# Head of a fused embedding, attention and feed-forward block: load order, first normalisation on ScalarE, one product moved

### What is the reference?

```python
h = concatenate([patches(x) @ W_tok, txt], axis=1)   # 8 x (64 image + 128 text) tokens, 256 wide
xn = layernorm(h)
def branch(w, gamma, beta):                           # for v, k, q
    y = xn @ w.T
    y = (y - mean over tokens) * rsqrt(var over tokens + 1e-5) * gamma + beta
    return sigmoid(4 * (y - 1))
att = heads(q * k) * scale @ (heads(v).T @ heads(v))  # 16 heads
h = h + att @ Wp.T + bp
h = h + (layernorm(gelu(layernorm(h) @ sign_up.T)) * ln_w + ln_b) @ sign_down.T
# sign_*: weights rounded to -1, 0, 1 by their mean absolute value
```

### What does the change do?

- The embedding chunks are loaded one place earlier against the text: chunks 0, 1, 2, text 0, chunk 3, text 1, chunk 4, `squares` (the identity of the transposes), chunk 5.
- The first text group is normalised by ScalarE as scale times h plus an offset; GpSimd makes the offset from the negated mean. VectorE no longer does it.
- TensorE runs five chunks before the first transposes and the sixth behind them, and the first value product ahead of the second transposes. Two products take their low parts last, with waits for each part.

```diff
--- before.py
+++ after.py
@@ -231,6 +231,8 @@
         norm_rstd, _, _ = place("norm_rstd", [P, 2, TILES])
         norm_minus_mean, _, _ = place("norm_minus_mean", [P, TILES])
         norm_offset, _, _ = place("norm_offset", [P, TILES])
+        text_minus_mean, _, _ = place("text_minus_mean", [P, GROUP_TILES])
+        text_offset, _, _ = place("text_offset", [P, GROUP_TILES])
         bn_stats, _, _ = place("bn_stats", [P, 3 * DIM_CHUNKS, GROUPS * 6])
         bn_moments, _, _ = place("bn_moments", [P, 3 * DIM_CHUNKS, 2])
         bn_var, _, _ = place("bn_var", [P, 3 * DIM_CHUNKS])
@@ -303,7 +305,8 @@
         pool_constants = sem("pool_constants")
         norm_stat, norm_moment = sem("norm_stat"), sem("norm_moment")
         norm_var_ready, norm_rstd_ready = sem("norm_var_ready"), sem("norm_rstd_ready")
-        xn_ready, xn2_ready = sem("xn_ready"), [sem(f"xn2_ready_p{pair}") for pair in range(PAIRS)]
+        text_minus_mean_ready, text_offset_ready = sem("text_minus_mean_ready"), sem("text_offset_ready")
+        xn_ready, xn2_ready = [sem(f"xn_ready_n{n}") for n in range(GROUPS)], [sem(f"xn2_ready_p{pair}") for pair in range(PAIRS)]
         minus_mean_ready, offset_ready = sem("minus_mean_ready"), sem("offset_ready")
         xT_hi_ready, xT_lo_ready = sem("xT_hi_ready"), sem("xT_lo_ready")
         bn_constants = sem("bn_constants")
@@ -388,12 +391,12 @@
 
             load_embed(0)
             load_embed(1)
+            load_embed(2)
             load_text(0)
-            load_embed(2)
+            load_embed(3)
             load_text(1)
-            load_embed(3)
+            load_embed(4)
             sp.dma_start(squares[:, :], squares_in).then_inc(identity_loaded, 16)
-            load_embed(4)
             load_embed(5)
             sp.dma_start(w_qkv[:, :, 0:DIM], w_qkv_in[:, :, 0:DIM]).then_inc(w_v_loaded, 16)
             sp.dma_start(w_qkv[:, :, DIM:3 * DIM], w_qkv_in[:, :, DIM:3 * DIM]).then_inc(w_kq_loaded, 16)
@@ -442,7 +445,7 @@
                 bank = claim(what)
                 for i, t in enumerate(tiles_of(group)):
                     if k == 0:
-                        pe.wait_ge(xn_ready, GROUP_TILES * order.index(group) + i + 1)
+                        pe.wait_ge(xn_ready[order.index(group)], i + 1)
                     last = pe.transpose(bank[:, P * i:P * (i + 1)], xn[:, t, P * k:P * (k + 1)], identity)
                 last.then_inc(bank_full[BANK[what]], 1)
 
@@ -457,6 +460,24 @@
                         at = 2 * P * k + P * i
                         last = pe.transpose(bank[:, at:at + P], xn[:, t0 + i, P * k:P * (k + 1)], identity)
                 last.then_inc(bank_full[BANK[("x2T", pair)]], 1)
+
+            def qkv_lows_last(m, c, group, n):
+
+                what = ("qkv", m, c, group)
+                bank = claim(what)
+                e = slice(DIM * m + P * c, DIM * m + P * (c + 1))
+                pe.wait_ge(w_qkv_hi_ready, m + 1)
+                for k in range(DIM_CHUNKS):
+                    pe.wait_ge(xT_hi_ready, DIM_CHUNKS * n + k + 1)
+                    pe.matmul(bank, w_qkv_hi[:, k, e], xnT_hi[:, k, cols(group)], start=(k == 0), stop=False)
+                pe.wait_ge(w_qkv_lo_ready, m + 1)
+                for k in range(DIM_CHUNKS):
+                    pe.matmul(bank, w_qkv_lo[:, k, e], xnT_hi[:, k, cols(group)], start=False, stop=False)
+                for k in range(DIM_CHUNKS):
+                    pe.wait_ge(xT_lo_ready, DIM_CHUNKS * n + k + 1)
+                    last = pe.matmul(bank, w_qkv_hi[:, k, e], xnT_lo[:, k, cols(group)], start=False,
+                                     stop=(k == DIM_CHUNKS - 1))
+                last.then_inc(bank_full[BANK[what]], 1)
 
             def qkv(m, c, group, lows_ready=None):
                 what = ("qkv", m, c, group)
@@ -604,19 +625,15 @@
                     transpose_xn(k, group)
 
             first, second, image = order
-            for f in range(4):
+            for f in range(5):
                 embed_chunk(f)
             pe.wait_ge(identity_loaded, 16)
             xnT_group(first)
-            embed_chunk(4)
             embed_chunk(5)
+            qkv_lows_last(V, 0, first, 0)
             xnT_group(second)
-            pe.wait_ge(w_qkv_lo_ready, 1)
-            pe.wait_ge(xT_lo_ready, 2)
-            qkv(V, 0, first)
             qkv(V, 1, first)
-            pe.wait_ge(xT_lo_ready, 4)
-            qkv(V, 0, second)
+            qkv_lows_last(V, 0, second, 1)
             xnT_group(image)
             qkv(V, 1, second)
             qkv(V, 0, image, lows_ready=DIM_CHUNKS * 2)
@@ -784,6 +801,11 @@
             first, second, image = order
             act.preload_act_table(ACT.Sigmoid)
 
+            act.wait_ge(text_loaded[0], 16)
+            act.wait_ge(text_offset_ready, 1)
+            for i, t in enumerate(tiles_of(first)):
+                act.activation(xn[:, t, :], h[:, t, :], ACT.Identity, bias=text_offset[:, i:i + 1],
+                               scale=norm_rstd[:, 0, t:t + 1]).then_inc(xn_ready[0], 1)
             act.wait_ge(w_v_loaded, 16)
             w_hi(V)
             for k in range(DIM_CHUNKS):
@@ -935,14 +957,23 @@
                     pool.wait_ge(row_term_ready, n + 1)
                     pool.tensor_tensor(h[:, t, :], h[:, t, :], row_term[:, :], ALU.add).then_inc(h2_complete, 1)
 
-            norm_rsqrt(1, 1)
-            norm_rsqrt(2, 2)
-            norm_rsqrt(3, 0)
+            first, second, image = order
+            ts = slice(GROUP_TILES * first, GROUP_TILES * (first + 1))
+            pool.wait_ge(norm_moment, GROUP_TILES)
+            pool.tensor_scalar(text_minus_mean[:, :], norm_moments[:, 0, ts, 0], -1.0, None, ALU.mult)\
+                .then_inc(text_minus_mean_ready, 1)
+            norm_rsqrt(1, first)
+            pool.wait_ge(text_minus_mean_ready, 1)
+            pool.wait_ge(norm_rstd_ready, 1)
+            pool.tensor_tensor(text_offset[:, :], text_minus_mean[:, :], norm_rstd[:, 0, ts], ALU.mult)\
+                .then_inc(text_offset_ready, 1)
+            norm_rsqrt(2, second)
+            norm_rsqrt(3, image)
             bn_rsqrt(0)
             bn_rsqrt(1)
             pool.wait_ge(proj_bias_loaded, 16)
-            pool.wait_ge(xn_ready, TILES)
-            first, second, image = order
+            for n in range(GROUPS):
+                pool.wait_ge(xn_ready[n], GROUP_TILES)
             add_bias(range(0, 4))
             bn_rsqrt(qkv_index(K, 0))
             pool.wait_ge(bn_ready, qkv_index(K, 0) + 1)
@@ -993,7 +1024,7 @@
                 dve.wait_ge(norm_rstd_ready, n + 1)
                 for t in tiles_of(group):
                     dve.tensor_scalar(xn[:, t, :], h[:, t, :], norm_moments[:, 0, t, 0:1],
-                                      norm_rstd[:, 0, t:t + 1], ALU.subtract, ALU.mult).then_inc(xn_ready, 1)
+                                      norm_rstd[:, 0, t:t + 1], ALU.subtract, ALU.mult).then_inc(xn_ready[n], 1)
 
             def w_lo(m):
                 e = slice(DIM * m, DIM * (m + 1))
@@ -1126,7 +1157,6 @@
             norm_statistics(0, 0, tiles_of(first))
             dve.wait_ge(text_loaded[1], 16)
             norm_statistics(0, GROUP_TILES, tiles_of(second))
-            normalise(0, first)
             normalise(1, second)
             w_lo(V)
             for k in range(DIM_CHUNKS):
```

### Where does the old version spend its time?

One profiled execution on the slowest core, in us unless ns is written; L12 is line 12 of the kernel. 1 busy time (PEld: TensorE's weight loads), 2 busy tenths in 40 slices (PEclk: granted clock), 3 DMA queues, 4 the chain that ended last, 5 costly groups with the idle time before them and its releaser, 6 DMA issues.

```text
span 127.6 us, 2530 instructions
## 1 busy us (share of the span) xinstructions
PE 122.1 (96%) x966; PEld 106.7 (84%) x966; DVE 101.6 (80%) x244; ACT 67.6 (53%) x102; POOL 59.3 (46%) x79
## 2 busy tenths in 40 slices
PE   6989999999999999899999999999999999999991
PEld 6966888888788897599977858898899899999990
DVE  0059989798989799968899699998899959995621
ACT  4000577896999460598036658797763555530000
POOL 1006020017580145159237999998899893200000
PEclk9999999999999999999999999999999999999999
DMA  4999992011000300000000000000001110112212
GB/s 144 297 386 402 414 412 81 0 42 42 0 0 0 87 3 5 0 0 5 0 0 0 0 0 8 0 0 3 5 0 41 41 41 5 41 41 82 78 50 82
DMA packets 4620, 9.06 MB, mean 71 GB/s; under 512 B 640, under 2 KB 2688, under 8 KB 4352
## 3 DMA queue, kind: packets, MB, share of 16 engines
q1 hardware_dynamic: 4608, 8.90, 19.8%
HBM read 6.80 MB, written 1.57 MB: 66 GB/s over the span
## 4 chain that ended last, share of the span: by engine, by line
PE 58%; DVE 21%; DMA 6%; POOL 6%; issue 3%; SPq 2%; ACT 1%; DVEq 0%; POOLq 0%
PE psum L431 18%; PE psum L437 8%; PE psum L562 8%; PE psum L569 8%; DMA embed<-embed_in 6%; DVE bn_stats L1021 6%; PE psum L597 4%; PE psum L473 3%; POOL bn_rstd L899 3%; DVE up_sign L1037 2%; DVE down_sign L1043 2%; PE psum L458 2%; PE psum L446 2%; POOL h L906 2%; PE psum L515 1%
## 5 line engine op out<-in xcount | busy, mean ns | idle before, releaser
L431 PE MATMUL psum<-down_sign,gT_hi 128*128 128x256 f32 x96 | 23.6, 286 | 0.0
L431 PE MATMUL psum<-down_sign,gT_lo 128*128 128x256 f32 x96 | 23.3, 283 | 0.0
L781 ACT ACTIVATE gT_hi<-psum,columns 128x512 fp32r<-128x512 f32 x24 | 15.1, 688 | 8.1 <-PE psum L437 8.1
L431 PEld LDWEIGHTS psum<-down_sign,gT_lo 128*128 128x128 f32 x96 | 18.4, 191 | 0.1
L431 PEld LDWEIGHTS psum<-down_sign,gT_hi 128*128 128x128 f32 x96 | 18.3, 191 | 0.1
L1101 DVE SCALAR_TENSOR_TENSOR gT_lo<-psum,columns,gT_hi 128x512 fp32r<-128x512 f32 x24 | 16.8, 742 | 1.6 <-ACT gT_hi L781 1.5
L776 ACT ACTIVATE g<-psum 128x1024 f32<-128x1024 f32 x12 | 12.3, 1025 | 5.6 <-PE psum L569 4.6
L1087 DVE BATCH_NORM_STATS2 g_stats<-g 128x6 f32<-128x512 f32 x24 | 15.2, 673 | 0.0
L749 ACT ACTIVATE act_qkv<-psum,bn_shift,bn_slope 128x512 f32<-128x512 f32 x18 | 12.7, 784 | 4.0 <-DVE bn_shift L1055 4.0
L473 PE MATMUL psum<-xnT_hi,w_qkv_hi 128*128 128x512 f32 x36 | 14.7, 408 | 0.0
L473 PE MATMUL psum<-xnT_lo,w_qkv_hi 128*128 128x512 f32 x36 | 14.1, 391 | 0.0
(11 more groups left out here) (99 smaller groups left out, 245.2 us busy)
## 6 DMA issues: line engine op xcount, KB each, us to landing
embed<-embed_in SPq DMA_DIRECT2D x6, 384.0 KB, 7.1
out<-h SPq DMA_DIRECT2D x12, 128.0 KB, 1.7
h<-text_in SPq DMA_DIRECT2D x2, 512.0 KB, 6.6
w_up<-w_up_in SPq DMA_DIRECT2D x1, 1024.0 KB, 9.6
w_down<-w_down_in SPq DMA_DIRECT2D x1, 1024.0 KB, 11.7
w_qkv<-w_qkv_in SPq DMA_DIRECT2D x1, 512.0 KB, 8.4
w_qkv<-w_qkv_in SPq DMA_DIRECT2D x1, 256.0 KB, 7.8
w_proj<-w_proj_in SPq DMA_DIRECT2D x1, 256.0 KB, 11.8
```

Source lines behind the costliest of these rows:

```text
L431: last = pe.matmul(dst, stationary, moving, start=(i == 0), stop=(i == len(pairs) - 1))
L781: act.activation(gT_hi[s % 2][:, c, :], full(("gT", c, order[s])), ACT.Copy, scale=ln_w[:, c:c + 1])\
```

### How long did it take before?

| | before |
|---|---|
| time, median of 3 runs | 129.61 us |
| the profiled execution | 129.38 us, span 127.6 us |
| TensorE (PE) busy | 122.1 us, 96% |
| VectorE (DVE) busy | 101.6 us, 80% |
| ScalarE (ACT) busy | 67.6 us, 53% |
| GpSimd (POOL) busy | 59.3 us, 46% |
| chain that ended last | PE 58%, DVE 21%, DMA 6%, POOL 6% |

### What did the forecast say?

VectorE's low parts of the image's transposes bound the head: start at 14.0, plus 10.3 us of work and about 0.5 us of wait, ends at 24.8 to 24.9, about 0.2 us later than before; forecast 129.8 us, range 129.2 to 130.4.

### Faster or slower?

Run time stayed within half a per cent, down by 0.44%.

| | before | changed |
|---|---|---|
| time, median of 11 runs each, taken together | 129.67 us | 129.25 us |
| ratio, 95% interval | | 0.9956 [0.9938, 0.9975] |
| the profiled execution | 129.38 us, span 127.6 us | 129.30 us, span 127.5 us |

The kernel became faster by 0.4%. The two profiled executions differ by much less, 0.08 us; what part of the gain is explained, and what stays open, is said behind the experiments. First the page of the changed kernel: span, and busy time (share) of each engine.

A forecast was written before the change was run, and what follows sets the result against it.

The forecast's parts named there:

- The right place: Head: the time depends on when VectorE finishes the low parts of the image's transposes, before at 24.68 us.
- its 0.7 us: TensorE in the head: the 0.7 us saved on chunk waits is lost again at the image's transposes, near 22.4 us.
- the second text group lands near 10.8 us: Loads: the second text group lands when chunk 3 did, near 10.8 us instead of 9.8.
- the second transposes' high parts keep VectorE waiting about 0.5 us: VectorE in the head: ScalarE copies image tiles ahead of the second transposes, a wait of about 0.5 us.
- TensorE's wait of 0.4 us near 54 us: Behind the head: TensorE, otherwise dense, waits 0.4 us for VectorE's last low parts at 54.2 us.
- VectorE's work from its first normalisation on: VectorE in the head: 13.06 us, less waits of 0.52 and 0.85 and 1.4 moved, leaves 10.3 us.
- half of the row of eight, 1.4 us: VectorE in the head: four of eight normalisations go to ScalarE, 2.83 / 2 = 1.4 us removed.
- From landing to the first normalisation: Second text group: from landing near 10.8 us, statistics and GpSimd's power end at 14.0, when VectorE can normalise.
- The forecast's strongest way to the other side: Head: VectorE has no new wait and text lands sooner; its chain ends 0.4 us sooner, time 129.2 us.

### Why was the prediction wrong?

The forecast was 129.8 us, slightly slower; the kernel took 129.25, 0.4% less, inside the range of 129.2 to 130.4 but on the other side.

**The main cause of the gain.** VectorE starts the low parts of the image's transposes, which it subtracts once ScalarE has copied the high parts, sooner after the loads: 12.23 us after the sixth load of the queue landed (chunk 3 before, the second text group after), where it was 12.53 before. All that follows takes 104.2 us in every trace. Before, the landing of chunk 3 set that start: TensorE, which had lost 0.7 us to late chunks, ran on from there without a listed wait, and VectorE waited 0.85 us ahead of the low parts. After, the landing of the second text group sets it, through VectorE's list (with GpSimd's power and ScalarE's copies of the image in between), and that wait is gone. One more operation of 0.6 us on VectorE cost nothing in the kernel before (129.56 against 129.60 us) and about 0.5 us in the changed one (129.78 against 129.25, in sessions of their own; 0.61 us in the traces, counted from the landing). It is a narrow lead: in an execution whose text landed 0.86 us sooner, TensorE was the limit again and the distance was 12.51 us. The low parts still started 0.64 us sooner there than in the kernel before, since TensorE no longer waits for chunks.

**The right place was named, the loss put at a wrong one.** That the image's low parts on VectorE decide, and that TensorE's saved waits can't count in full, held in the first profiled execution: they started 0.06 us sooner, though TensorE had lost no time to chunks. But the forecast let TensorE lose its 0.7 us at the image's transposes, until about 22.4 us, for tiles that come late from VectorE. The trace lists no wait there, and TensorE began them at 21.90 us, against 22.12 before. What it lost, it lost at the start: its embedding matmuls began 0.43 us apart until 7.10 us and 0.22 us apart after that. In the kernel before, the slower stretch ended at 4.96 us; in the changed kernel's second profiled execution it ended at 6.23 us, and TensorE began the image's transposes at 21.41, the whole 0.7 us sooner than before.

That the second text group lands near 10.8 us held within the scatter of the loads (11.10 in the first profile); it doesn't have the same bytes ahead of it as chunk 3 had, as the forecast says (2048 KB, not 2176), but both end behind the same 2560 KB. That the second transposes' high parts keep VectorE waiting about 0.5 us held (0.52). The forecast also read TensorE's wait of 0.4 us near 54 us as one for VectorE's last low parts. That row names no releaser and ends at 53.08 us; for those low parts TensorE waited 0.16 us at 54.18. No term of the sum hangs on it.

**The step that failed is the size of VectorE's work.** The sum counted from the landing of the text (10.8 us) to the end of the image's low parts (24.8 to 24.9): 14.0 us. Measured, from 11.10 to 24.60, it was 13.5. Two terms were too large. Three rows of the kernel before show where:

```profile
13.81 0.63 ACT L728 ACTIVATE w_qkv_hi<-w_qkv 128x512 fp32r<-128x512 f32 x1 [11.81 <-DMA w_qkv<-w_qkv_in]
...
14.47 0.69 DVE L1001 TENSOR_TENSOR w_qkv_lo<-w_qkv,w_qkv_hi 128x512 fp32r<-128x512 f32 x1
...
21.84 0.69 DVE L1021 BATCH_NORM_STATS2 bn_stats<-psum 128x6 f32<-128x512 f32 x1
```

- VectorE's work from its first normalisation on was put at 10.3 us; it was 24.60 - 14.12 - 0.52 = 9.96. Of the 0.3 us between them, 0.14 lie in the four normalisations taken off. I had taken half of the row of eight, 1.4 us. But from its start to the start of the next operation that row took 14.47 - 11.62 = 2.85 us, and four normalisations take 1.29 measured the same way (14.12 to 15.41 after the change). So the eight held 0.27 us of waits too short to be listed, and taking four off saves 1.56 us. The waits fit GpSimd's power, which ended at 13.03, behind the first four (the fifth starts 0.48 us after the fourth, the others 0.32 to 0.33 us apart), and ScalarE's high part of the value weights, which ended at 13.81 + 0.63 = 14.44, just before the next row. Another 0.10 us lies in the wait ahead of the image's low parts, listed with 0.85 us: from the start of the operation ahead of it to the low parts it took 1.55 us before (21.84 to 23.39) and 0.60 after (22.73 to 23.33), 0.95 less. The rest is rows that were a few hundredths shorter.
- From landing to the first normalisation I counted 3.2 us; it took 3.02. GpSimd's power took 1.24 us before, beside VectorE's normalisations, and 1.01 after.

With 9.96 and 3.02 the same sum puts the end of the low parts at 24.3 for a text that lands at 10.8, 0.4 us ahead of the kernel before: the sign turns. The forecast's strongest way to the other side gave 129.2 us, for a VectorE without a new wait and a text that lands sooner than placed. In the first profile the wait was there and the text landed later than placed; that this figure is close to the measured 129.25 us is luck.

**What each part is worth is not decided.** The new load order alone made the kernel slower, 130.86 us against 129.60, since VectorE still had to normalise both text groups and TensorE waited 1.1 us for the first. The changed kernel without the new load order took 129.30 us beside 129.60 (interval of the ratio 0.9955 to 1.0009, not decided), with TensorE's waits for chunks back; by time that can't be told from the changed kernel's 129.25 us, so only the trace speaks for the load order. Without the moved product it took 129.34 beside 129.54 (0.997 to 1.0018), with a new wait of 0.34 us on TensorE for VectorE's low parts; the changed kernel took 128.85 us beside the same 129.54. The normalisation on ScalarE was not run alone. The prediction had counted the moved product only as what keeps VectorE waiting for 0.5 us at the second group's low parts. That was wrong too: with the old order that wait was 0.52 us as well, and the moved product saves TensorE's wait.

**What stays open.** From the landing of the same bytes the traces show a gain of 0.30 us. The times show 0.42, and 0.69 in a second session (ratio 0.9965, 0.9943 to 0.9988). The sixth load landed between 10.24 and 11.36 us in the five traces with the new order and between 10.86 and 11.31 in the three with the old one, and TensorE's slower stretch at the start ended anywhere from 4.9 to 7.1 us; whether the new order also lands sooner on the average, or this is scatter, eight traces don't tell.

The Trainium skill, in "Perfetto Trace Analysis", section "Identifying the Most-Contended Engine", says to optimise first the engine with the highest occupancy, with TensorE judged by its weight loads and by its share of peak instead, and its section "Optimization Strategy" adds that this engine may change from regime to regime. Only the second bears on this head: over the span TensorE's weight loads were busy 84% of the time (its matmuls 96%) and VectorE 79%, yet 0.6 us added to VectorE's list in the head cost 0.5 us.

### What carries over to other kernels?

When two engines run nearly level, adding a small operation to the one at the disputed place shows which of them has room, and whether a change has swapped them. A sum over an engine's list is best taken from start to start of single operations measured without neighbours that wait, since short waits hide within a row of several instructions: here 0.27 us in a row of eight, and two terms that were 0.5 us too large together turned the sign. Compare traces from the landing of the load that releases the chain, not from the start of the span, when landings scatter by more than the effect.

### What did the runs show of the hardware?

Loads of one and the same order landed at scattered times: the second text group at 9.83, 9.98 and 10.30 us in the old order, at 10.24 to 11.36 us in the new one. An earlier landing went with a shorter time: the changed kernel's two profiled executions, with landings at 11.10 and 10.24 us, took 129.30 and 128.70 us.

In all eight traces TensorE's embedding matmuls of 256 columns began 0.43 us apart at first and 0.22 us apart later. The change came between 4.9 and 7.1 us, also for one and the same program (7.10 and 6.23 us), while the granted clock is given as 1.0 throughout. What sets its time no run isolated.

GpSimd's power over 128x4 elements took 1.24, 1.24 and 1.25 us in the three traces in which VectorE was normalising from SBUF beside it (in the kernel before, the same with one more operation, and that with the new load order) and 1.01 us in the five in which VectorE was waiting. Beside VectorE's statistics of text in SBUF, the power of the first group took 1.01 to 1.04 us in all eight, so not every VectorE operation there lengthens it. The Trainium skill, in "Trainium Architecture — The Big Picture", section "What this means for kernel authors", says that VectorE and GpSimd contend for a shared pair of ports, by an exclusive lock. The longer power agrees with such contention; no run here isolated it.
